# Softplus with e in PSUM and e + 1 in SBUF, and a third B product on VectorE in odd groups of the full scan

## The edit

In the softplus of windows 1 to 5, e is written to the PSUM bank `fb` over its argument. A new ScalarE instruction `W` writes e + 1 to SBUF, and one VectorE instruction makes d = ((e + 1) - 1) - e from the two, where it made (e + 1) - 1 from e alone before. TensorE adds three terms, not four. Bank `fb` is free only after `d`, and `d` waits for `W`. In odd groups of full windows VectorE makes three of the four products with B and GpSimd one (before: two and two in every group).

```diff
 def by_vec(w, g):
-    return 1 if w.warm else 2
+    return 1 if w.warm else 2 + g % 2
...
-PE_SOFT = ((25, "dt0"), (29, "dt1"), (30, "sm0"), (33, "dt2"), (36, "sm1"), (37, "dt3"), (40, "sm2"), (44, "sm3"),
+PE_SOFT = ((25, "dt0"), (29, "dt1"), (32, "sm0"), (33, "dt2"), (36, "sm1"), (37, "dt3"), (40, "sm2"), (44, "sm3"),
...
-            *[(32 + 4 * i, f"E{i}") for i in range(NT)], *[(33 + 4 * i, f"L{i}") for i in range(NT)],
-            *[(37 + 4 * i, f"D{i}") for i in range(NT)], (51, "Z0"), (54, "Z1"), (57, "Z2"), (59, "Z3"), (61, "SZ"))
+            *[(32 + 4 * i, f"E{i}") for i in range(NT)], *[(33 + 4 * i, f"{x}{i}") for i in range(NT) for x in "LW"],
+            *[(38 + 4 * i, f"D{i}") for i in range(NT)], (51, "Z0"), (54, "Z1"), (57, "Z2"), (59, "Z3"), (61, "SZ"))
...
-DVE_FULL = table(*[(31 + 4 * i, f"d{i}") for i in range(NT)], *[(36 + 4 * i, f"dx{i}") for i in range(NT)])
+DVE_FULL = table(*[(32 + 4 * i, f"d{i}") for i in range(NT)], *[(37 + 4 * i, f"dx{i}") for i in range(NT)])
...
                 elif name[0] == "E":
-                    act.wait_ge(s_act, FRONT.act_at(f, f"A{i}"))
-                    op = nc.scalar.activation(soft_e(f, i), soft_e(f, i), ACT.Exp, scale=-1.0)
+                    act.wait_ge(s_act, FRONT.act_at(f, f"R{i}" if f.at else f"A{i}"))
+                    to = front_bank(f, f"dt{i}")[:, :] if f.at else soft_e(f, i)
+                    op = nc.scalar.activation(to, soft_e(f, i), ACT.Exp, scale=-1.0)
...
+                elif name[0] == "W":
+                    i = int(name[1])
+                    act.wait_ge(s_act, FRONT.act_at(f, f"E{i}"))
+                    op = nc.scalar.activation(soft_e(f, i), front_bank(f, f"dt{i}")[:, :], ACT.Identity, bias=1.0)
...
-                            act.wait_ge(s_pe, FRONT.pe_at(f, f"sm{i - 2}"))
+                            act.wait_ge(s_dve, FRONT.dve_at(f, f"d{i - 2}"))
...
-                    dve.wait_ge(s_act, FRONT.act_at(f, f"E{i}"))
+                    dve.wait_ge(s_act, FRONT.act_at(f, f"W{i}" if f.at else f"E{i}"))
                     if i and f.at:
                         dve.wait_ge(s_pe, FRONT.pe_at(f, f"sm{i - 1}"))
-                    op = nc.vector.tensor_scalar(soft_d(f, i), soft_e(f, i), 1.0, -1.0, ALU.add, ALU.add)
+                    if f.at:
+                        op = nc.vector.scalar_tensor_tensor(soft_d(f, i), soft_e(f, i), -1.0,
+                                                            front_bank(f, f"dt{i}")[:, :], ALU.add, ALU.subtract)
+                    else:
+                        op = nc.vector.tensor_scalar(soft_d(f, i), soft_e(f, i), 1.0, -1.0, ALU.add, ALU.add)
...
+                    elif was[:2] == "dt":
+                        pe.wait_ge(s_dve, FRONT.dve_at(of, f"d{was[2]}"))
...
-                    terms = ((ident, soft_e(f, i)), (neg_ident, soft_d(f, i)), (ident, soft_l(f, i)), (ident, dt_slot(f, i)))
+                    terms = ((neg_ident, soft_d(f, i)), (ident, soft_l(f, i)), (ident, dt_slot(f, i)))
```

More of the change, by code:

```diff
@@ L103, in soft_parts @@
             ((b, "XP"), *[(s + 4 + k // 2, f"{x}{i}") for i, s in tiles for k, x in enumerate("ARE")],
-             *[(s + 6, f"L{i}") for i, s in tiles], *(() if warm else [(s + 12, f"D{i}") for i, s in tiles])),
-            (*[(s + 4, f"d{i}") for i, s in tiles],
+             *[(s + 6, f"{x}{i}") for i, s in tiles for x in "LW"], *(() if warm else [(s + 12, f"D{i}") for i, s in tiles])),
+            (*[(s + 5, f"d{i}") for i, s in tiles],
              *([(s + 8, f"ss{i}") for i, s in tiles] if warm else ()),
@@ L149 @@
                  (29, "XP"), *ACT_SOFT)
-DVE_FULL = table(*[(31 + 4 * i, f"d{i}") for i in range(NT)], *[(36 + 4 * i, f"dx{i}") for i in range(NT)])
+DVE_FULL = table(*[(32 + 4 * i, f"d{i}") for i in range(NT)], *[(37 + 4 * i, f"dx{i}") for i in range(NT)])
 POOL_FULL = table((3, "hs0"), (3, "hl2"), (7, "hs1"), (7, "hl3"), (11, "hs2"), (15, "hs3"), (19, "hl0"), (23, "hl1"))
 POOL_LAST = only(POOL_FULL, lambda name: name not in ("hl0", "hl1"))
-EMPTIED_BY = {"x": "X", "c": "V", "z": "Z", "d": "R", "k": "K"}
+EMPTIED_BY = {"x": "X", "c": "V", "z": "Z", "k": "K"}
 PROJ_PE, PROJ_ACT = {7: 0, 11: 1, 14: 2, 17: 3}, {13: 0, 17: 1, 20: 2, 22: 3}
@@ L674, in front @@
                         act.wait_ge(s_pe, FRONT.pe_at(f, f"sm{i - 1}"))
-                    op = nc.scalar.activation(soft_l(f, i), soft_e(f, i), ACT.Ln, bias=1.0)
+                    e = front_bank(f, f"dt{i}")[:, :] if f.at else soft_e(f, i)
+                    op = nc.scalar.activation(soft_l(f, i), e, ACT.Ln, bias=1.0)
+                elif name[0] == "W":
+                    i = int(name[1])
+                    act.wait_ge(s_act, FRONT.act_at(f, f"E{i}"))
+                    op = nc.scalar.activation(soft_e(f, i), front_bank(f, f"dt{i}")[:, :], ACT.Identity, bias=1.0)
                 elif name[0] == "K":
```

## The program it belongs to

```python
xi, z = jnp.split(x @ in_W.T, 2, axis=-1)            # 512 channels each
xc = silu(causal_conv(xi, 4 taps) + conv_b)
x_dbl = xc @ xproj_W.T                               # 16 for dt, 16 B, 16 C
dt = softplus(x_dbl[..., :16] @ dt_W.T + dt_b)
h = exp(dt * A) * h + (dt * xc) * B                  # at every token, 16 states per channel
y = sum_over_states(h * C) + xc * D
out = (y * silu(z)) @ out_W.T
# both directions -> concatenated @ proj_W.T -> + x, layer norm -> experts -> layer norm
```

## The kernel as it stood

| | value |
|---|---|
| median of 3 runs | 807.12 us |
| the profiled execution | 805.12 us, span 803.3 us on its slowest core |
| VectorE (DVE) busy | 655.4 us, 82% |
| TensorE (PE) busy | 589.8 us, 73% |
| GpSimd (POOL) busy | 550.7 us, 69% |
| ScalarE (ACT) busy | 480.3 us, 60% |
| spans of the 8 cores | 793.4 to 803.3 us |

### One profiled run, no edit

The page is one execution under the profiler, slowest core; times in us unless marked ns, Lnnn a source line. Parts: engine busy times, 40 slices in busy tenths (PEclk is TensorE's granted clock), DMA queues, the critical chain, the costliest instruction groups (busy, mean ns, idle before and its releaser), DMA issues.

```text
span 803.3 us, 6617 instructions; the slowest of 8 cores (793.4 to 803.3 us)
## 1 busy us (share of the span) xinstructions
PE 589.8 (73%) x1796; PEld 264.7 (33%) x1796; DVE 655.4 (82%) x901; ACT 480.3 (60%) x845; POOL 550.7 (69%) x220
## 2 busy tenths in 40 slices
PE   5896889889585548679558598697283357797994
PEld 2331334334231012234122134122051234354883
DVE  1387777568788999998999998899989999795536
ACT  2459557777668637765937865876734246640453
POOL 0038557656859959999969999999993638781000
PEclk9998789999787769989779889699576689587997
DMA  4249775543720431842233342324232003000000
GB/s 125 77 163 213 253 171 187 202 177 100 266 105 0 160 124 67 279 134 106 61 125 116 120 131 105 101 112 166 82 119 105 0 2 104 1 0 1 13 14 27
DMA packets 23132, 88.67 MB, mean 110 GB/s; under 512 B 3291, under 2 KB 4837, under 8 KB 15542
## 3 DMA queue, kind: packets, MB, share of 16 engines
q1 hardware_dynamic: 23094, 88.24, 33.7%
HBM read 74.20 MB, written 14.03 MB: 110 GB/s over the span
## 4 chain that ended last, share of the span: by engine, by line
PE 25%; DVE 21%; POOL 8%; issue 8%; ACT 8%; DVEq 0%; ACTq 0%; POOLq 0%
DVE h L1217 9%; POOL p L926 6%; PE mb L1323 4%; PE fb L1354 4%; PE y L1498 3%; DVE u L1191 3%; DVE zs L1001 3%; POOL u L913 3%; PE mb L1391 2%; ACT da L833 2%; DVE small L1083 1%; PE fb L1476 1%; PE fb L1365 1%; PE da L1438 1%; PE da L1465 1%
## 5 line engine op out<-in xcount | busy, mean ns | idle before, releaser
L1217 DVE TENSOR_TENSOR_SCAN h<-da,state,u 128x512 f32<-128x512 f32 x256 | 313.3, 1264 | 22.7 <-ACT da L833 11.4
L926 POOL TENSOR_TENSOR p<-h,c_rows 128x2048 f32<-128x2048 f32 x63 | 286.2, 4543 | 64.9 <-DVE h L1217 48.8
L833 ACT ACTIVATE da<-dt_s,a_neg 128x512 f32<-128x512 f32 x384 | 257.5, 688 | 116.4 <-DVE h L1217 95.1
L913 POOL TENSOR_TENSOR u<-dtx_s,b_rows 128x1024 f32<-128x1024 f32 (+1 forms) x96 | 260.6, 2717 | 59.4 <-DVE h L1205 49.5
L1498 PE MATMUL y<-p,fold 128*32 128x512 f32 x504 | 75.3, 675 | 33.7 <-POOL p L926 33.7
L1205 DVE SCALAR_TENSOR_TENSOR h<-da,u 128x512 f32<-128x512 f32 x128 | 82.9, 683 | 20.8 <-ACT da L833 15.4
L1191 DVE TENSOR_TENSOR u<-b_ps,dtx_s 128x1024 f32<-128x1024 f32 (+1 forms) x80 | 87.6, 1095 | 8.2 <-DMA dtx_s<-dtx_d 3.2
L1365 PE MATMUL fb<-x_t,fw 128*128 128x512 f32 x128 | 68.6, 663 | 19.3 <-DMA fw<-in_fw 11.5
L1323 PE MATMUL mb<-zs,ident 128*128 128x512 f32 x48 | 31.2, 736 | 37.5 <-DVE zs L1001 29.4
L1354 PE MATMUL mb<-xi,fw 128*128 128x512 f32 x112 | 53.5, 622 | 4.4 <-ACT xc L728 4.4
L1365 PEld LDWEIGHTS fb<-x_t,fw 128*128 128x128 f32 x128 | 25.1, 206 | 57.3 <-issue 43.4
(11 more groups left out here) (281 smaller groups left out, 885.7 us busy)
## 6 DMA issues: line engine op xcount, KB each, us to landing
dtx_s<-dtx_d SPq DMA_DIRECT2D x24, 1024.0 KB, 9.5
dt_s<-dt_d SPq DMA_DIRECT2D x16, 1024.0 KB, 6.1
dt_s<-to_end_d SPq DMA_DIRECT2D x8, 1026.0 KB, 8.5
b_rows<-bc SPq DMA_DIRECT2D x6, 1024.0 KB, 6.4
dtx_d<-dt_and_rows SPq DMA_DIRECT2D x24, 256.0 KB, 4.8
dt_d<-dt_and_rows SPq DMA_DIRECT2D x16, 256.0 KB, 2.3
c_rows<-bc SPq DMA_DIRECT2D x16, 256.0 KB, 5.4
x_t<-in_x_t SPq DMA_DIRECT2D x6, 512.0 KB, 4.9
```

What stands on the lines that cost most here:

```text
L833: nc.scalar.activation(da[s % DA][:, :], src, ACT.Exp, scale=a_neg[:, w.dir, s:s + 1]).then_inc(s_exp, 1)
L913: nc.gpsimd.tensor_tensor(u[:, at + own:at + 4, :], dtx_s[:, i % 2, own:4, :], b_rows[:, w.buf, q:q + 1, :].broadcast_to([P, 4 - own, T]), ...
L926: nc.gpsimd.tensor_tensor(p[:, to:to + 4, :], h[:, at:at + 4, :], c_rows[:, q:q + 1, :].broadcast_to([P, 4, T]), ALU.mult).then_inc(s_mul, 1)
L1217: nc.vector.tensor_tensor_scan(h[:, s % RING, :], da_s, u_s, state[:, w.dir, s:s + 1], ALU.mult, ALU.add).then_inc(s_scan, 1)
```

## A guess before measuring

It took nearly full VectorE and GpSimd to bound the full windows. From 807 us it took 2 for VectorE's sum and 10 for its idle time, and added 3 for later `d` and `fb`: 798 us, 785 to 812 in 8 of 10.

## On the chip

Change in run time: +2.0%.

The changed kernel takes 823.63 us (median of 4 runs, 820.46 to 826.37), the kernel before 807.34 us (median of its 4): ratio 1.0204, interval 1.0163 to 1.0245. It is slower, where 798 us was forecast, and lies outside the range. The profiled execution took 823.77 us, with a span of 822.0 us on its slowest core. Every ratio here is of undisturbed runs alone, while medians and ranges also hold runs in which some cores showed a lower clock and took longer.

What follows compares the result with a forecast made beforehand.

Steps and rivals of the forecast that it cites:

- VectorE and GpSimd are both nearly full, so time falls only where both are relieved: Full windows: VectorE busy 109.3 of 115 us at first, GpSimd 107.0; time falls also where a stall of one holds the other.
- The 10 us that were to come from VectorE's idle time: First three full-window stretches: of VectorE's 5.7, 7.1 and 7.9 us idle, perhaps half, 10 us, goes as GpSimd gets ahead.
- d takes 0.73 us each, 8.8 us for 12, since it reads PSUM: VectorE, full windows: d, held at 27.1 us for 12, would read PSUM like dt * xc, unheld, and take 8.8 us.
- That the long ones end while GpSimd's long products run: Full windows: long d instructions, one of 10.05 us, end while GpSimd's long products run, and GpSimd then lacks scans.
- The third product costs VectorE 16.4 us: VectorE, 32 groups: 511 ns more each, 16.4 us more in all, spread evenly.
- d's 18: VectorE, full windows: the new d takes 18 us less, most of it in the first two stretches.
- `W` and one matmul less lie on engines with room; later `d` and the hold of `fb` cost 3 us: New softplus: three matmuls for four and 20 `W` of about 0.6 us fit; later `d` and `fb` add 3 us.
- In the warm windows the shorter d and `W` about cancel: Warm windows: the shorter d (12.1 us for 8 before) and the added `W` about cancel.
- the strongest way to the other side: `W`, `d`, freed bank and sum start late, VectorE waits for `da`, products add 16 us: 814 us; slower by over 0.3%: 0.18.

## Looking back

### Why the prediction was wrong

**The main cause.** The change has two parts that work against each other, and the one that was forecast to be nearly free is the dear one. The third product on VectorE alone, with the old softplus, takes 782.6 us (ratio to the kernel before 0.9687): 25 us won. With the new softplus added it takes 823.6 us (1.0204): 41 us lost. The new softplus without the product takes 836.5 us (1.0349): 29 us lost.

**How the new softplus costs 41 us.** It ties three engines into rings of waits. In the order of one tile of 128 channels: TensorE adds the terms in bank `mb` (the sum, 4.2 us in the mean of windows 2 to 4; windows 0 and 1 are the warm ones, and the softplus of a window runs beside the scans of the one before it), then comes the logarithm `L` on ScalarE, which waits for the sum before it because the logarithm has one buffer, then the new `W`, then d on VectorE, which waits for `W`. From there two ways lead to the next sum: over a scan, the product with B on VectorE and dt * xc, which frees bank `mb`; or over the next argument in `fb`, which stands ahead of the sum in TensorE's order and may only be made once d has read `fb`. The profile's chain of work that ended last, in a softplus of the changed kernel, walks one way and then the other (start us, us, what):

```profile
422.03 4.12 PE mb L1336 x6
...
426.72 0.59 ACT zs L682
427.31 0.59 ACT da L840
...
427.95 0.52 DVE h L1228
...
429.15 1.16 DVE u L1202
...
430.88 0.75 DVE dt_and_rows L1056
...
431.68 4.45 PE mb L1336 x6
...
436.20 0.22 ACT zs L677
...
436.70 0.60 ACT zs L682
...
437.32 0.70 DVE zs L1009
...
438.07 1.85 PE fb L1325 x2
439.92 2.00 PE y L1503 x2
441.92 1.87 PE y L1511 x8
443.79 1.75 PE mb L1336 x2
```

(L1336 is the sum, L677 `L`, L682 `W`, L1009 d, L1325 the next argument, L1056 dt * xc. In the first of the two rounds an exponential on ScalarE behind `W` and d on VectorE end within 0.15 us of each other in front of the scan.) From one sum to the next it is 9.7 us by the first way and 12.1 us by the second. In the mean of the cores the first two of the three rounds of a full window take 10.2 and 10.1 us, 7.8 and 7.2 before. Before the change d waited for neither `L` nor `W`, and the argument only for the relu.

A second SBUF buffer for the logarithm, which takes `L` and `W` out of both rings, brought the kernel to 800.6 us (ratio 0.9908), 23 us of the 41. Shortening one ring alone did less. With dt * xc moved ahead of the scan and the product the ratio was 1.0115 (median 821.6 us), about 7 us: the softplus stretches of windows 2 to 4 took 33 to 34 us in half of the cases and 37 to 39 in the others. With e moved to SBUF, so that `fb` is free early, the kernel took 824.6 us; that shortened the two warm windows by 7.3 us, but d was held again in warm and full windows alike. What is left between 800.6 and 782.6 us lies for the most part in the warm windows (90.5 and 89.8 us for 85.7 and 83.0), where the hold of `fb` acts. One part was not tried apart: the change also moved d, dt * xc and the first sum to later slots, and of these only dt * xc was put back.

**Point by point.**

- *VectorE and GpSimd are both nearly full, so time falls only where both are relieved.* Right of the kernel before, and the product alone shows it: 25 us from relieving GpSimd of 33.5 us (550.7 to 517.2) at a price of 17 us on VectorE. As a guide to the changed kernel it failed: VectorE then idled 13 to 15 us in each 110 us or so between 245 and 580 us, and no engine was full. A ring of waits was the limit, and a sum of busy times cannot show one. The 10 us that were to come from VectorE's idle time did not come, as that idle time grew.
- *d takes 0.73 us each, 8.8 us for 12, since it reads PSUM.* Right: 8.2 us, at most 0.69 each. But it is not a gain of the new form alone. With the old form and the third product the 12 took 7.2 us, since most of them then began while GpSimd was idle. The term was put down to the wrong part of the change. That the long ones end while GpSimd's long products run was misread: the two that took 9.69 and 10.05 us outlasted three such products and ended 0.3 us after the last. The page "SBUF — State Buffer" of the Trainium skill, section "Who interferes with whom", says that a VectorE instruction with at most one input in SBUF, outside the 2-port modes, does not contend with GpSimd, and that one with two contends with a GpSimd instruction that reads SBUF. The traces agree: the same instruction took 687 ns in the median with one input in PSUM, and 2336 ns (longest 4321) with both in SBUF.
- *The third product costs VectorE 16.4 us.* Right in size (55.4 + 38.5 - 76.6 = 17.3 us). What it brings was undersized: 10 us plus a part of d's 18 in the sum, 25 us net when measured.
- *`W` and one matmul less lie on engines with room; later `d` and the hold of `fb` cost 3 us.* This is the step that failed. ScalarE did have room on the whole (60% busy) and TensorE too; but `W` stands between sum and d, 0.5 us behind `L`, and `L`'s own wait came into d's way with it. Where the forecast had 3 us, the new softplus as a whole cost 41 us on top of the product. The matmul less hardly shortened the sum: with three terms it took 4.2 us in the mean of windows 2 to 4, with four 4.5 before, as TensorE spent more of the time at the lower clock. The granted clock in steps 32 to 48 of window 3 on the slowest core was 0.72, against 0.88 before and 0.90 with the product alone.
- *In the warm windows the shorter d and `W` about cancel.* Wrong: d fell from 12.1 to 5.4 us, and the windows still grew by 10.5 us.
- *Named as the strongest way to the other side, with 814 us and a chance of 0.18 for a slower kernel: the chain through `W`, `d` and the freed bank starts late.* That chain is what happened, and it cost 10 us more than this rival gave. Two of its parts were not so. The products that it counted as a cost were a gain. And it put VectorE's wait at the exponentials: these waits rose by 12.6 us (26.8 to 39.4 us), but the larger one was for `W` itself, 25.4 us in the full windows and 2.9 in the warm ones.

### What to carry to other kernels

When a change makes an instruction wait for one more engine, or holds a buffer until a later reader, write down the circle from that instruction back to itself, with each engine's program order in it, and compare its length with the time of one round; room in busy shares says nothing about it. If an instruction of a two-buffered stage waits on a one-buffered neighbour, give the neighbour its second buffer before moving slots: two rings that share a piece are shortened for sure only at that piece (23 us here, for 7 from moving slots). When an edit gives less than its sum, look at every core and window before dropping the theory: here it had worked in half of them. And time the two halves of a joint change apart: one of them here was worth 3% alone.

### What the runs showed of the hardware that was not expected

- A VectorE instruction that is held by GpSimd can stay held over several GpSimd instructions: a 0.4 us TENSOR_SCALAR that began while a 4.5 us product ran lasted 9.69 us, over the products of 2.34, 4.49 and 2.34 us behind it. What was running when it began made the difference. Of 24 such instructions that began during a 4.5 us product 13 took 9.4 to 10.1 us; of 54 that began during a 2.35 us product all but one took at most 2.6 us, though for 50 of them the next product followed without a gap. A 6% smaller load on GpSimd (517.2 us busy for 550.7, with the third product alone) ended the long holds in the full windows, where none of the 96 took over 1.43 us.
- On TensorE the same piece of work took a very different time by the clock that its waits had left it. In a sum the pieces follow each other every 0.85 us at the lower level of the clock (1.2 GHz) and every 0.43 us at the full one (2.4 GHz). In the kernel before, the 66 sums that TensorE began with under 1 us of idle time before them took 3.6 to 3.7 us, and those behind 1.5 us or more took 5.3 us in the mean (3.7 to 6.7). Idle time a little earlier counts too: in the changed kernel the sum at 422.0 us took 4.2 us with no idle time just before it, but TensorE had idled 7.9 us up to 418.1, and a sum at 202.8 us took 2.7 us. So a wait in front of TensorE was often paid for twice.
